# A Perceiver-style megakernel on eight cores: the down and expert weights loaded behind the last context pair, their sums, mean and centring in the tail

## The diff under test

The load of `WA` moves from behind pair 20 to behind the last pair, ahead of the other weights of the tail. GpSimd's weight sums move from its turn 24 of the pair loop to behind that loop. The matmul of the mean moves from turn 28 to behind the first tile's sixth chunk of the down projection, and writes another PSUM bank. VectorE's two halves of the centring move from turns 29 and 30 to just ahead of the two residual sums of the second tile. TensorE waits for `WA` itself ahead of the first tile's down projection, and for `WN` ahead of the second tile's.

```diff
-SMALL_AFTER, VALUE_AFTER, DOWN_AFTER = 2, 2, 20
+SMALL_AFTER, VALUE_AFTER = 2, 2
-WSUM_AT = 24
-CENTRE_AT = (29, 30)
+        WMEAN_PS = CT_PS[0]
...
@@ sync, in the loop over the pairs and behind it
-                if i == DOWN_AFTER:
-                    sp.dma_start(WA[:, :, :], d["wa"]).then_inc(down_w_loaded, 16)
+            sp.dma_start(WA[:, :, :], d["wa"]).then_inc(down_w_loaded, 16)
             sp.wait_ge(ct_filled, PAIRS - SLOTS + 1)
             sp.dma_start(WUPN[:, :, :], d["wupn"]).then_inc(mid_w_loaded, 16)
...
@@ gpsimd, in the loop and behind it
-                if i == WSUM_AT:
-                    weight_sums()
-
+            weight_sums()
             pool.wait_ge(scan_w_loaded, 64)
             pool.tensor_tensor(TAPW[:, :, :], TAPB[:, :, :], ...
...
@@ vector
-                V.tensor_tensor(WN[:, part, 0:NW], WA[:, part, :], GEN_PS[:, 0:NW].unsqueeze(1)...
+                V.tensor_tensor(WN[:, part, 0:NW], WA[:, part, :], WMEAN_PS[:, 0:NW].unsqueeze(1)...
...
-                if i in CENTRE_AT:
-                    centred(CENTRE_AT.index(i))
...
             for half in range(2):
+                centred(half)
                 add_up(1, half, S_PS[half])
             stats(1, 1)
...
@@ tensor, in the loop and behind the last pair
-                if i == CENTRE_AT[0] - 1:
-                    pe.wait_ge(wsum_step, WSUM_STEPS)
-                    pe.wait_ge(xt2_copied, 2)
-                    mm(GEN_PS[:, 0:NW], EMEANS[:, :], WSUM[:, 0, :], start=True, stop=True).then_inc(wmean_filled, 1)
...
-            pe.wait_ge(wn_made, 2)
+            pe.wait_ge(down_w_loaded, 16)
+            pe.wait_ge(xt2_copied, 2)
             down(0, GEN_PS, 0, 3, 0, NW, down_filled)
             probs_by_key(last)
             down(0, GEN_PS, 3, 5, 0, NW, down_filled)
...
             down(0, GEN_PS, 5, 6, 0, NW, down_filled)
+            pe.wait_ge(wsum_step, WSUM_STEPS)
+            mm(WMEAN_PS[:, 0:NW], EMEANS[:, :], WSUM[:, 0, :], start=True, stop=True).then_inc(wmean_filled, 1)
 
             pe.wait_ge(ctx_copied, PAIRS // GROUP)
             for half in range(2):
                 values_up(1, half, S_PS[half])
...
+            pe.wait_ge(wn_made, 2)
             for half in range(2):
                 pe.wait_ge(xt2_copied, 3 + half)
                 down(1, CT_PS[1], half * EC // 2, (half + 1) * EC // 2, 0, DM, down_filled)
```

More of the change, by code:

```diff
@@ L516, in centred @@
                 dve.wait_ge(wmean_filled, 1)
-                V.tensor_tensor(WN[:, part, 0:NW], WA[:, part, :], GEN_PS[:, 0:NW].unsqueeze(1).broadcast_to([P, EC // 2, NW]),
+                V.tensor_tensor(WN[:, part, 0:NW], WA[:, part, :], WMEAN_PS[:, 0:NW].unsqueeze(1).broadcast_to([P, EC // 2, NW]),
                                 ALU.subtract).then_inc(wn_made, 1)
```

## The computation

```python
# x (64, 32, 1024), ctx_4096 (64, 257, 1024); all float32
x = x + xattn(layernorm(x), ctx_4096, Wq_d, W_qk, Wkv_d, Wv_u)
x = x + attn(layernorm(x), w_down, b_down, w_up, b_up, gate1, ...)
x = x + ffn(layernorm(x), A, B, Wr)

def xattn(Q, K, ...):                    # 64 steps, one context of 257 keys each
    C_q, C_kv = Q @ Wq_d, K @ Wkv_d      # K is read once: 67 MB over the 64 steps
    attn = softmax(scores((C_q @ W_qk), C_kv) / sqrt(64))
    return attn @ (C_kv @ Wv_u), per head

def attn(x, ...):
    h = gelu(transpose(x @ w_down.T + b_down))      # w_down: 128 x 1024
    h = hydra(hydra(h))                  # two layers: short convolution, scan both ways, gate
    h = h_mid + alpha * h_mid + (1 - alpha) * h
    return x + transpose(h @ w_up.T + b_up)

def ffn(x, A, B, Wr):                    # 4 experts of rank 16, the best two of them
    gates = softmax(top_2(x @ Wr.T))
    return sum(gates * ((x @ A.T) @ B.T)) * 4
```

## Where the time went without the edit

| | us |
|---|---|
| median of 2 runs | 289.59 (288.91 to 290.26) |
| the profiled execution's own time | 289.79 |
| its span on the slowest core (core 1) | 288.0 |
| spans of the eight cores | 284.0 to 288.0 |

### Its profile

One profiled execution on the slowest core, in us unless ns is written; L12 is line 12 of the kernel. 1 busy time (PEld: TensorE's weight loads), 2 busy tenths in 40 slices (PEclk: granted clock), 3 DMA queues, 4 the chain that ended last, 5 costly groups with the idle time before them and its releaser, 6 DMA issues.

```text
span 288.0 us, 5301 instructions; the slowest of 8 cores (284.0 to 288.0 us)
## 1 busy us (share of the span) xinstructions
PE 249.5 (87%) x2117; PEld 167.7 (58%) x2117; DVE 106.6 (37%) x320; ACT 80.5 (28%) x215; POOL 29.2 (10%) x99
## 2 busy tenths in 40 slices
PE   0489989986999899899896998898799899899795
PEld 0467555554556555555564555565455699798461
DVE  0613122411143342124221543411163437958743
ACT  1113122221021212112111222212122148757351
POOL 6200000000000000000000013500000410000020
PEclk9999999999799999999997999999999979999999
DMA  6999999999999999999999999999999600000003
GB/s 145 315 331 339 305 343 341 331 341 328 350 341 329 337 345 340 337 344 336 336 332 333 339 345 330 324 350 331 343 309 290 208 6 2 0 2 1 2 0 146
DMA packets 12856, 75.66 MB, mean 263 GB/s; under 512 B 1696, under 2 KB 2080, under 8 KB 4896
## 3 DMA queue, kind: packets, MB, share of 16 engines
q1 hardware_dynamic: 12832, 75.32, 78.8%
HBM read 74.27 MB, written 1.05 MB: 262 GB/s over the span
## 4 chain that ended last, share of the span: by engine, by line
DMA 57%; PE 30%; DVE 5%; SPq 4%; issue 2%; ACT 1%; POOL 0%; DVEq 0%; ACTq 0%
DMA K<-ctx 57%; PE CT_PS L994 11%; PE S_PS L1200 2%; PE S_PS L1016 2%; SPq L309 1%; PE CTX_PS L1047 1%; PE GEN_PS L1200 1%; PE S_PS L1062 1%; PE GEN_PS L1069 1%; DVE K L649 1%; PE C_PS L1021 1%; PE CTX_PS L1055 1%; PE CT_PS L1069 1%; PE CTX_PS L1238 1%; DVE K L643 1%
## 5 line engine op out<-in xcount | busy, mean ns | idle before, releaser
L994 PE MATMUL CT_PS<-K,WKV 128*64 128x256 f32 x1024 | 126.1, 389 | 18.3 <-DMA K<-ctx 17.6
L994 PEld LDWEIGHTS CT_PS<-K,WKV 128*64 128x64 f32 x1024 | 73.2, 138 | 53.0 <-issue 13.1
L474 DVE TENSOR_REDUCE NEGMAX<-S_PS 128x1 f32<-128x257 f32 x32 | 13.5, 421 | 93.3 <-PE S_PS L1016 93.3
L820 ACT ACTIVATE PR<-S_PS,NEGMAX 128x257 f32<-128x257 f32 x32 | 15.3, 477 | 105.9 <-DVE NEGMAX L474 105.9
L813 ACT COPY CT<-CT_PS 128x256 f32<-128x256 f32 x32 | 11.9, 373 | 50.8 <-PE CT_PS L994 50.8
L399 POOL COPY PL<-PR 128x1 f32<-128x1 f32 x32 | 5.9, 184 | 184.3 <-DVE PR L484 184.3
L1016 PE MATMUL S_PS<-CT,QB 128*128 128x257 f32 x64 | 22.5, 435 | 0.1
L491 DVE TENSOR_TENSOR PD<-PT_PS,CONSTS 32x512 f32<-32x512 f32 x8 | 5.4, 679 | 30.9 <-PE PT_PS L1036 30.9
L1016 PEld LDWEIGHTS S_PS<-CT,QB 128*128 128x128 f32 x64 | 10.1, 197 | 10.0 <-issue 9.6
L1047 PE MATMUL CTX_PS<-PT,C 128*64 128x64 f32 x256 | 14.5, 234 | 0.0
L1029 PE MATMUL PT_PS<-CONSTS,PR 128*128 128x128 f32 x64 | 14.0, 300 | 0.0
(11 more groups left out here) (250 smaller groups left out, 280.0 us busy)
## 6 DMA issues: line engine op xcount, KB each, us to landing
K<-ctx SPq DMA_DIRECT2D x62, 1024.0 KB, 27.6
K<-ctx SPq DMA_DIRECT2D x4, 512.0 KB, 25.4
X<-x SPq DMA_DIRECT2D x2, 512.0 KB, 6.7
out<-XN SPq DMA_DIRECT2D x4, 256.0 KB, 2.2
WA<-wa SPq DMA_DIRECT2D x1, 784.0 KB, 30.6
TAPB<-taps SPq DMA_DIRECT2D x1, 616.0 KB, 16.8
WQ<-wq SPq DMA_DIRECT2D x1, 512.0 KB, 8.4
WQK<-wqk SPq DMA_DIRECT2D x1, 512.0 KB, 10.4
```

The costliest lines, as they stand in the source:

```text
L474: V.reduce_max(NEGMAX[:, i % 2:i % 2 + 1], S_PS[i % 2][:, 0:NKV], AX.X, negate=True).then_inc(max_made, 1)
L820: A.activation(PR[:, i % 2, :], S_PS[i % 2][:, 0:NKV], ACT.Exp, bias=NEGMAX[:, one], scale=1.0, accum_out=SUMS[:, one]).then_inc(exp_made, 1)
L994: last = mm(CT_PS[i % 2][c * LKV:(c + 1) * LKV, 0:KMAIN], WKV[:, e, :], K[:, i % SLOTS, e, c, :], start=e == 0, stop=e == EC - 1)
```

## Timing with the edit

The edit hardly moved the run time (-0.45%).

| | before | after |
|---|---|---|
| median | 289.48 us | 288.36 us |
| ratio, 95% interval | 1 | 0.9955 (0.9939 to 0.9972) |
| the profiled execution's own time | 289.79 us | 287.26 us |
| its span on the slowest core | 288.0 us (core 1) | 285.4 us (core 0) |
| spans of the eight cores | 284.0 to 288.0 us | 282.7 to 285.4 us |

The ratio is 1.3 us of 289.5, between 0.8 and 1.8 us. The medians are over all executions, the ratio over those in which no die fell behind at a lower clock (37 of the changed kernel's 44). The two profiled executions stand 2.6 us apart in the span; they are one execution of each kernel, so the gain is read from the ratio, and the profiles only show where it lies.

A forecast was written before the change was run, and what follows sets the result against it. The prediction took the context stream to bound the kernel until about 206 us, with TensorE gapless behind it to the pairs' end. Its sum was 289.6 - 2.4 + 0.5 = 287.7 us; it predicted 287.8 us, range 286.2 to 289.7.

The forecast's parts named there:

- The stream bounds the pairs, and every piece lands sooner: Context stream: 0.803 MB taken out ahead of the last eleven pairs at 335 GB/s lands pieces from pair 21 2.4 us sooner.
- The weights land well ahead of their first use: End of the stream: the moved weights land some 2.4 us behind the last pair, well ahead of their first use.
- The mean's matmul delays the up-projection by some 0.4 us: Tail, TensorE: sums end at 226.9 us, then the mean's matmul, about 0.4 us, precedes the up-projection otherwise due at 227.0.
- The second centring fits between the two residual sums almost wholly: Tail, VectorE: the second half of the centring fits almost wholly between the second tile's two residual sums; one centring takes 0.97 us.
- 0.5 us for the whole tail: Tail: all time added by the moved sums, mean's matmul and centring together, 0.5 us.
- The forecast's way to a slower kernel: Tail: late or slower sums cost 3 us or more, stream returns only 2 us: 290.7 us; no separate chance given.

The follow-up runs named there:

- the kernel before with the idle matmuls: Kernel before plus three 128x128 matmuls nothing reads, behind the first tile's sixth down-projection chunk, where TensorE waits for context copies: ratio 0.9963, 1.1 us faster.

## Afterwards

### Why the prediction was right, and which of its steps was wrong

The kernel went from 289.5 to 288.4 us, a ratio of 0.9955 (0.9939 to 0.9972) or 1.3 us. The forecast was 287.8 us, 1.8 us faster, in a range of 286.2 to 289.7. The main cause is the one that was forecast: 784 KB less stand in the stream of context pairs, so it ends sooner.

**The stream bounds the pairs, and every piece lands sooner: right.** The forecast took 0.803 MB out of a stream at 335 GB/s and called that 2.4 us. This is the main cause of the gain. With only the load's place undone, and sums, mean and centring left in the tail, the kernel was 0.6 us slower than before (0.0 to 1.3) instead of 1.3 us faster. With the load made four times instead of once the kernel was 7.3 us slower, 2.4 us for each further load; with the load left out altogether it was 1.9 us faster (1.2 to 2.7). In the two profiles the last scores matmul starts at 221.7 us before and at 219.1 us after, mean of the eight cores. The Trainium skill, page "HBM Reference", section "Specifications (TRN2)", gives each core about 358 GB/s when both of a pair stream; the 335 to 337 GB/s of this trace is a little less, and the trace's rate is the one that gives 2.4 us.

**The weights land well ahead of their first use: right that nothing waits, but the margin is small.** On the slowest core the transfer lands at 219.3 us and is first read at 222.2 us. On the other seven it lands only 0.3 to 0.9 us ahead of the first read.

**The mean's matmul delays the up-projection by some 0.4 us: right in kind, a little large.** The forecast had GpSimd's sums end just as TensorE would start the values' up-projection. They took 3.6 us (1.84 + 1.69 and gaps), as read off before, and TensorE waited 0.60 us for them. But that wait stood where it had waited 0.77 us for the context copies anyway, and the matmul could start a little before these were done, so the up-projection started 0.26 us later, counted from the last scores.

**The second centring fits between the two residual sums almost wholly: wrong.** It takes 0.96 us, and on a core that kept its clock VectorE's gap between the sums was 0.21 us before. The forecast read a gap of 1.02 us, on core 1:

```profile
230.86 0.69 DVE L511 TENSOR_TENSOR X<-X,S_PS 128x512 f32<-128x512 f32 x1 [1.48 <-PE S_PS L1062]
232.57 0.69 DVE L511 TENSOR_TENSOR X<-X,S_PS 128x512 f32<-128x512 f32 x1 [1.02 <-PE S_PS L1062]
```

In just that stretch TensorE ran there at half its clock: the up-projection between the sums took 3.09 us, and 2.05 us on a core at full clock. A slack measured in a stretch with a fallen clock was counted as if it belonged to the schedule. In the changed kernel the second sum ends later by this centring, TensorE waits 0.49 us for it ahead of the last transposes, and these start 0.74 us later than before, counted from the last scores, where the forecast said 0.5 us for the whole tail. On the chip the moved work alone, with the load left early, cost 0.6 us (0.0 to 1.3); the time could not have told 0.5 from 0.74 us, only the traces do.

**The forecast's way to a slower kernel, sums that run late and hold the tail up by 3 us or more, did not come.** The sums ran as fast in the tail as in the loop (1.84 us against 1.86 us for the first step), and the wait for them was 0.60 us.

**What stays open.** 2.4 us less 0.6 us is 1.8 us, and 1.3 us (0.8 to 1.8) was measured. The pieces' intervals are wide enough to hold the 0.5 us between them. Two things in the record could take a part of it, and how much was not isolated.

The first is a low clock during the stream. In nine of the changed kernel's 44 executions two or four cores had a mean granted clock of 0.88 to 0.90, and these cores' spans average 288.0 us; in the 32 executions without any core below 0.93 the average is 284.2 us. Such cores showed no gain from a shorter stream, though few of them are on record: 288.1 us before (14 cores) and 288.3 us with the load left out (four cores), where the cores of undisturbed executions went from 288.3 to 286.2 us. A trace points to the reason. In the kernel before with the idle matmuls, core 2 (the first line) had a clock of 0.81 from 30 to 180 us; TensorE was busy for 150.0 of these 150 us, and did not wait for a key piece once up to the end of the pairs. Core 4 (the second), at full clock, was busy for 134.2 us, and waited 17.7 us for keys up to the end of the pairs.

```profile
30.00:180.00 150.00, 150.00 (x1101) 85.27 (x1099) 42.77 (x133) 30.39 (x94) 7.66 (x48) 0.81 1.00 334
...
30.00:180.00 150.00, 134.19 (x1144) 82.99 (x1144) 44.04 (x137) 31.91 (x100) 9.40 (x50) 1.00 1.00 334
```

At 0.81 TensorE has no idle time left to give back when keys land sooner.

The second is that `WA` now stands ahead of the tail's other weights. GpSimd, which multiplies the tap weights as soon as they have landed, was done 2.8 us before its next work came on core 4 of the kernel before, and 0.7 us after the change (0.4 us on core 3). That costs nothing in this profile, but with the late load and no sums and centring these weights came so late on one core that the stretch grew by 0.8 us.

### What to carry to other kernels

In a kernel that is bound by a stream of transfers and ends in a tail without any, a load that is not needed before the tail can be queued behind the stream; here it was worth its bytes at the stream's rate, as long as TensorE had its full clock, and the work that it drags along is charged at what the tail has no room for. Check on every core how long before its first use the moved load lands, and what it pushes back. Read the room in the tail on a core or a stretch in which TensorE had its full clock: a gap on VectorE beside matmuls at half clock is longer than the schedule has. And look at the granted clock of each stretch on all cores before counting, as a fall behind a short wait can be worth as much as the change itself.

### What the runs showed of the hardware

A wait of 0.77 us, in a stretch where TensorE was 56% to 68% busy, was followed by a clock at the 1.2 GHz level on six of eight cores before and on 14 of 32 over four kernels with the same gap, for 1.4 to 1.6 us of lost time each. With 0.83 us of matmuls that compute nothing in it, it was followed by none on 16 cores. Three further loads of 784 KB in the stream cost 7.3 us together, 2.4 us each. And a core whose clock was 0.81 through most of the stream kept TensorE busy without a break while its DMA engines moved 334 GB/s, the same rate as on a core at full clock.
